# Two half-height products in place of one block-diagonal product in a per-subject channel mix

## The diff under test

The moving operand of a mix is no longer a block-diagonal matrix of 128 rows and 128 columns. Each chunk is two products, one for each sample: the 64 partitions of the sample as rows, all 128 time steps as stationary columns, and the 64 columns of its weights as moving operand. The two alternate, on partitions 0 to 63 and on 64 to 127, and write to different PSUM banks, so that a tile still fills two banks, one for each sample. VectorE's addition of the bias reads the banks in runs of 64 elements and puts them in the old order. The two fills with zeros go, and the mixing weights are held for four tiles at a time instead of for all 16.

```diff
--- before.py
+++ after.py
@@ -126,7 +126,7 @@
         mix_w_loaded = [sem(f"mix_w_loaded{k}") for k in range(G)]
         stored = [sem(f"stored{k}") for k in range(G)]
         number_ready, zeroed, ident_ready = sem("number_ready"), sem("zeroed"), sem("ident_ready")
-        mix_w_zeroed, ones_ready = sem("mix_w_zeroed"), sem("ones_ready")
+        ones_ready = sem("ones_ready")
         subj_ready, bias_hi_ready, bias_split = sem("subj_ready"), sem("bias_hi_ready"), sem("bias_split")
         bias_rows_ready, bias_spread, bias_kept = sem("bias_rows_ready"), sem("bias_spread"), sem("bias_kept")
         cent_turned, cent_hi_ready, cent_split = sem("cent_turned"), sem("cent_hi_ready"), sem("cent_split")
@@ -156,7 +156,7 @@
                     subj_i[0:1, bass.ds(i * PER, PER)], engines=[mybir.EngineType.SP], min_val=0, max_val=S - 1,
                     skip_runtime_bounds_check_because="subjects are indices of the table")
                 for h, subject in enumerate(of_tile):
-                    sp.dma_start(mix_w[h * C:(h + 1) * C, bass.ds(i, 1), h * D:(h + 1) * D].rearrange("c a d -> c (a d)"),
+                    sp.dma_start(mix_w[h * C:(h + 1) * C, k, h * D:(h + 1) * D],
                                  cond_w[bass.ds(subject, 1), :, :].rearrange("a c d -> (a c) d")).then_inc(mix_w_loaded[k], 16)
 
             sp.dma_start(subj_i[:, :], subjects[0, :].partition_broadcast(K)).then_inc(subj_loaded, 16)
@@ -314,10 +314,6 @@
 
             dve.memset(ones_rows[:, :].bitcast(F32), 1.0).then_inc(ones_ready, 1)
             dve.memset(ones_col[:, :], 1.0).then_inc(ones_ready, 1)
-            for h in range(PER):
-                for other in range(PER):
-                    if other != h:
-                        dve.memset(mix_w[h * C:(h + 1) * C, :, other * D:(other + 1) * D], 0.0).then_inc(mix_w_zeroed, 1)
             dve.wait_ge(subj_loaded, 16)
             dve.wait_ge(number_ready, 3)
 
@@ -348,9 +344,10 @@
 
                 dve.wait_ge(mixed, G * g + k + 1)
                 s = k % 2
-                dve.tensor_tensor(y_all[:, bass.ds(g * G + k, 1), :, :].rearrange("p a c r -> p (a c) r"),
-                                  ps_big[:, 2 * s:2 * s + 2, :].rearrange("p a (c r) -> p (a c) r", r=P),
-                                  cond_bias[:, bass.ds(g * (G * P) + k * P, P)].unsqueeze(1).to_broadcast([P, FC, P]),
+                dve.tensor_tensor(y_all[:, bass.ds(g * G + k, 1), :, :].rearrange("p a c (h d) -> p (a c) h d", d=D),
+                                  ps_big[:, 2 * s:2 * s + 2, :].rearrange("p h (c d) -> p c h d", d=D),
+                                  cond_bias[:, bass.ds(g * (G * P) + k * P, P)].rearrange("p (h d) -> p h d", d=D)
+                                  .unsqueeze(1).to_broadcast([P, FC, PER, D]),
                                   ALU.add).then_inc(y_kept, 1)
 
             def lower_odd(i, k, n):
@@ -477,14 +474,16 @@
                                           w_raw[:, n, (QC * q + c) * P:(QC * q + c + 1) * P], ident[:, :])
                     mm.then_inc(w_turned, 1)
 
-            def mix(g, k, chunks=range(FC)):
+            def mix(k, chunks=range(FC)):
 
                 s = k % 2
                 for c in chunks:
-                    mm = pe.matmul(ps_big[:, 2 * s + c // QC, (c % QC) * P:(c % QC + 1) * P],
-                                   x_sb[:, k, c * P:(c + 1) * P],
-                                   mix_w[:, bass.ds(g * G + k, 1), :].rearrange("p a r -> p (a r)"),
-                                   start=True, stop=True)
+                    for h in range(PER):
+                        rows = slice(h * C, (h + 1) * C)
+                        mm = pe.matmul(ps_big[:, 2 * s + h, c * D:(c + 1) * D],
+                                       x_sb[rows, k, c * P:(c + 1) * P],
+                                       mix_w[rows, k, h * D:(h + 1) * D],
+                                       start=True, stop=True)
                 if chunks[-1] == FC - 1:
                     mm.then_inc(mixed, 1)
 
@@ -522,24 +521,23 @@
             pe.wait_ge(ident_ready, 1)
             pe.wait_ge(w_loaded[0], 16)
             turn_weights(0, 0)
-            pe.wait_ge(mix_w_zeroed, PER)
             for k in range(G):
                 pe.wait_ge(mix_w_loaded[k], 16 * PER)
                 if k >= 2:
                     pe.wait_ge(y_kept, k - 1)
                 if k == 0:
                     pe.wait_ge(first_x_loaded, 16)
-                    mix(0, 0, range(FC // 2))
+                    mix(0, range(FC // 2))
                     spread_bias(0)
                     pe.wait_ge(x_loaded[0], 16)
-                    mix(0, 0, range(FC // 2, FC))
+                    mix(0, range(FC // 2, FC))
                     pe.wait_ge(cent_loaded, 16)
                     for c in range(FC):
                         mm = pe.transpose(ps_score_t[:, c * K:(c + 1) * K], cent_raw[:, c * P:(c + 1) * P], ident[0:K, 0:K])
                     mm.then_inc(cent_turned, 1)
                 else:
                     pe.wait_ge(x_loaded[k], 16)
-                    mix(0, k)
+                    mix(k)
                 if k == 3:
                     pe.wait_ge(w_loaded[1], 16)
                     pe.wait_ge(w_split, 2)
@@ -553,7 +551,7 @@
                     pe.wait_ge(mix_w_loaded[k], 16 * PER * g + 16 * PER)
                     pe.wait_ge(y_kept, G * g + k - 1)
                     pe.wait_ge(x_loaded[k], 16 * g + 16)
-                    mix(g, k)
+                    mix(k)
                     if k == 0 or k == 2:
                         turn_scores(2 * g + k // 2 - 1)
                         pe.wait_ge(w_loaded[k // 2], 16 * g + 16)
```

## The computation

```python
# x (32, 64, 1024) f32; subjects (32,) int32; cond_w (32, 64, 64), cond_b (32, 1, 64)
# ffn_w (1024, 1024), ffn_b (1024,), centroids (64, 1024), assignments (1024,)
y = einsum('bct,bcd->bdt', x, cond_w[subjects]) + transpose(cond_b[subjects], (0, 2, 1))
rows = y.reshape(-1, 1024)                        # 2048 rows
dots = softmax(rows @ centroids.T / 0.1, axis=-1)
hits = dots > 0.01
query_sel = any(hits, axis=1)
row_sel = any(hits, axis=0)[assignments]
dense = rows @ ffn_w.T + ffn_b
out = x + where(query_sel[:, None] & row_sel[None, :], dense, 0).reshape(x.shape)
```

## Where the time went without the edit

| | before |
|---|---|
| median time | 246.73 us |
| profiled execution, its own time | 248.15 us |
| its span | 246.3 us |
| granted TensorE clock, mean | 0.996 |
| PE busy | 238.1 us (97%), 1376 instructions |
| PEld busy | 207.9 us (84%) |
| VectorE (DVE) busy | 136.4 us (55%) |
| ScalarE (ACT) busy | 46.6 us (19%) |
| GpSimd (POOL) busy | 39.9 us (16%) |
| mix matmuls (L484), 256 instructions | 31.8 us busy, 277 ns mean |
| addition of the bias to the mix (L351), 16 instructions | 19.5 us busy, 1222 ns mean |
| dense matmuls (L571) | 67% of the chain that ended last |

### Its profile

The page is one execution under the profiler, slowest core; times in us unless marked ns, Lnnn a source line. Parts: engine busy times, 40 slices in busy tenths (PEclk is TensorE's granted clock), DMA queues, the critical chain, the costliest instruction groups (busy, mean ns, idle before and its releaser), DMA issues.

```text
span 246.3 us, 3757 instructions
## 1 busy us (share of the span) xinstructions
PE 238.1 (97%) x1376; PEld 207.9 (84%) x1376; DVE 136.4 (55%) x209; ACT 46.6 (19%) x66; POOL 39.9 (16%) x27
## 2 busy tenths in 40 slices
PE   8797999999999999999999999999999999999993
PEld 7676999999888887898888889888888988888893
DVE  3783999999633217995444435444453543444443
ACT  2464555555212010101101010100101010000000
POOL 4043333333811200300030030003003000000000
PEclk9999999999999999999999999999999999999998
DMA  5787878740300001665331423222131413111112
GB/s 176 224 267 271 267 269 267 267 175 0 128 0 3 0 0 43 205 181 170 128 130 43 135 78 128 69 104 93 77 128 55 158 44 128 43 43 43 43 57 72
DMA packets 13530, 29.00 MB, mean 118 GB/s; under 512 B 3888, under 2 KB 4944, under 8 KB 13520
## 3 DMA queue, kind: packets, MB, share of 16 engines
q1 hardware_dynamic: 13376, 28.59, 34.4%
q0 software_dynamic: 144, 0.28, 0.4%
HBM read 20.47 MB, written 8.39 MB: 117 GB/s over the span
## 4 chain that ended last, share of the span: by engine, by line
PE 90%; SPq 4%; DMA 3%; issue 1%; DVE 1%
PE ps_big L571 67%; PE ps_big L484 9%; PE ps_score_t L497 6%; PE ps_score L571 5%; PE ps_turn L476 3%; DMA w_raw<-ffn_w_dram 3%; SPq L159 2%; DMA subj_i<-subjects_dram 1%; SPq L155 1%; SPq L148 1%; PE ps_score L506 1%; SPq L168 0%; PE ps_score_t L595 0%; PE ps_turn L603 0%; DVE ps_score L421 0%
## 5 line engine op out<-in xcount | busy, mean ns | idle before, releaser
L571 PE MATMUL ps_big<-wt_hi,y_hi 128*128 128x512 f32 (+1 forms) x256 | 96.6, 377 | 0.0
L571 PE MATMUL ps_big<-wt_lo,y_hi 128*128 128x512 f32 (+1 forms) x256 | 96.3, 376 | 0.0
L571 PE MATMUL ps_big<-wt_hi,y_lo 128*128 128x512 f32 (+1 forms) x256 | 96.2, 376 | 0.0
L212 POOL TENSOR_TENSOR y_lo<-y_all,y_hi 128x1024 fp32r<-128x1024 f32 x14 | 33.5, 2391 | 149.3 <-ACT y_hi L259 149.3
L571 PEld LDWEIGHTS ps_big<-wt_hi,y_hi 128*128 128x128 f32 x256 | 48.2, 188 | 9.0 <-issue 0.4
L571 PEld LDWEIGHTS ps_big<-wt_hi,y_lo 128*128 128x128 f32 x256 | 48.2, 188 | 8.9
L571 PEld LDWEIGHTS ps_big<-wt_lo,y_hi 128*128 128x128 f32 x256 | 48.2, 188 | 8.7
L412 DVE TENSOR_TENSOR ps_big<-ps_big,cond_bias 128x512 f32<-128x512 f32 (+1 forms) x24 | 16.0, 666 | 65.2 <-PE ps_big L571 65.2
L259 ACT ACTIVATE y_hi<-y_all 128x1024 fp32r (+1 forms) x28 | 29.6, 1057 | 111.2 <-PE ps_big L571 78.6
L484 PE MATMUL ps_big<-mix_w,x_sb 128*128 (+1 forms) x256 | 31.8, 277 | 1.7 <-issue 1.5
L484 PEld LDWEIGHTS ps_big<-mix_w,x_sb 128*128 128x128 f32 x256 | 30.0, 192 | 2.9 <-issue 2.0
(11 more groups left out here) (58 smaller groups left out, 136.0 us busy)
## 6 DMA issues: line engine op xcount, KB each, us to landing
x_sb<-x_dram SPq DMA_DIRECT2D x27, 512.0 KB, 4.1
out_dram<-x_sb SPq DMA_DIRECT2D x28, 256.0 KB, 2.0
w_raw<-ffn_w_dram SPq DMA_DIRECT2D x8, 512.0 KB, 3.6
out_dram<-x_sb SPq DMA_DIRECT2D x8, 128.0 KB, 1.9
x_sb<-x_dram SPq DMA_DIRECT2D x2, 256.0 KB, 3.6
mix_w<-cond_w_dram SPq DMA_DIRECT2D x32, 16.0 KB, 2.8
cond_bias<-ffn_b_dram SPq DMA_DIRECT2D x1, 512.0 KB, 4.1
y_all<-centroids_dram POOLq DMA_DIRECT2D x1, 256.0 KB, 3.9
```

The costliest lines, as they stand in the source:

```text
L212: eng.tensor_tensor(y_lo[:, :, k, :], y_all[:, bass.ds(i, 1), :, :].rearrange("p a c r -> p (a c) r"), y_hi[:, :, k, :].bitcast(F32), ALU. ...
L571: mm = pe.matmul(product_banks[bank][:, at:at + columns], y[:, c, k, :], w[:, c, first:first + columns], start=(c == 0 and m == 0), stop=( ...
```

## Timing with the edit

New time over old: 1.043, so slower.

The changed kernel takes 257.44 us (median of 2 runs, 257.00 and 257.88) against 246.73 us: ratio 1.043, 95% interval 1.036 to 1.051. It is slower, outside the range that was given (243.0 to 251.5), and on the other side of the 244.6 us forecast.

The account below looks back on a forecast made before the run. VectorE, nearly full in the first stage, was to let little of TensorE's saving through: 0.7 us in six pairs, about 1.5 at the stage's end, some 0.3 in the first pair, so 244.2, taken as 244.6 us; range 243.0 to 251.5.

Parts of the forecast that it names:

- hide behind transfers: First stage, first group: its tiles and the removed fills hide behind transfers, so they add nothing to the gain.
- The overlap: First-stage mixes: if products on the two halves of the partitions overlap, a tile needs 16 x 0.07 us.
- The term of the size: First-stage mixes: a tile takes 1.1 us in place of 1.8; TensorE has 1.4 us less per pair.
- The 0.07 us: Price per half-size mix instruction, from eight instructions with 64 rows and 64 columns: 0.71 us less a last 0.22.
- VectorE as the limit: First stage: VectorE, busy 5.61 of 6.00 us, lets the pair period fall only from 6.58 to about 6.45 us.
- the gain to 2.5 us: First stage: six pairs 0.7 us, end of stage about 1.5, first pair some 0.3; sum 246.7 - 2.5 = 244.2.
- The other side: First-stage mixes: halves don't overlap, a tile takes 2.24 us, 0.45 more, 12 tiles make 252 us; slower by over 2% 0.15.
- Its sum in runs of 64 elements: VectorE's sum in the first stage: reading runs of 64 elements may cost a little, so 244.6 us, not 244.2.

## Afterwards

### Why the prediction was wrong

The prediction was 244.6 us; the change took 257.44 us where the kernel before took 246.73.

**The main cause of the loss: TensorE's clock, about 6 us of 10.** The first group of four tiles was mixed in half-height products at a granted clock of 0.50 (1.2 GHz), from near 8.3 us until about 28.7 us. The kernel before waits as long (1.54 us) ahead of its first mix and then mixes in whole products, and in its trace the clock stays at 1.00 through the whole stage. The second group began at 29.41 us in place of 23.40. With the new products in the first group alone the second group began at 29.46 us and the kernel took 253.7 us where the kernel before took 247.8; with whole products in the first group and the new ones in the rest the clock held and it took 251.4. So the low clock goes with the half-height products of the first group. With whole products put between the new ones, and TensorE's waits in the group filled by them, the clock was 1.0 in four of four runs, and the second group began at 24.92 us although TensorE had 4.2 us more to do; so some 4.5 of the 6 us at least are the clock's. The prediction took the full clock for given and put the first group at nothing, as its tiles "hide behind transfers"; this is the step that failed most. TensorE was "busy" without a gap in the slow stretch, so the busy share did not show it.

What makes the clock fall is open, and it is not simply the half-height products. With the new products in the first group alone it fell inside a wait of 1.76 us, before the first of them had begun. With the wait ahead of the first mix filled it fell in the next one, of 1.31 us. But waits alone do not do it: the kernel before has waits of 1.54 and 1.64 us in this group and kept 1.00. Nor are the 64 rows needed: with the same products over all 128 rows and still 64 moving columns it fell too (0.50 from 10 to 40 us). Nor is a wait needed: with the two halves one after the other, not in turn, it fell near 49 us, when TensorE had been busy since 7.8 us. What is common to the runs in which it stayed down is 64 moving columns back to back behind the fall. And the full clock is not certain without the change either: one of seven executions of the kernel before had a mean clock of 0.975 and took 250.8 us.

The Trainium skill, "TensorE: Matmul & The Clock Gate", Part 1, has the clock go to 4/8 when TensorE has been idle and back to 8/8 when it has been busy. This trace has the two levels, but not that cure: from 12 to 23.5 us TensorE was busy without a gap, nearly all of it in half-height mixes, and the clock did not come back.

**The second cause: 0.63 us in each of six pairs, 3.8 us.** At full clock a pair of tiles took 7.21 us for 6.58. The prediction had 32 starts at 0.07 us each and two at a time, so 1.1 us a tile in place of 1.8. The overlap was right: alternating, the matmuls in flight change by two, and without alternation a tile took 3.39 us in place of 2.00. The term of the size was wrong. A start of a product with 64 moving columns takes 0.100 us on one half of the partitions and 0.110 us over all of them, what one with 128 columns took (0.112), so two overlapping halves cost a start of 0.112 us, exactly that of the whole product they replace: 16 starts before, 16 pairs of starts after. So the gain of 0.7 us a tile was nothing. The 0.07 us came from eight transposes of the same shape. They were a different operation, one instruction for each where an f32 product takes two, and nothing in the trace before showed that they stood for it. The score products in that trace pointed the other way, as a start with 256 moving columns took 0.12 us there, hardly more than the 0.112 us with 128:

```profile
34.76 0.28 PE L497 MATMUL ps_score_t<-y_lo,cent_parts 128*128 128x256 f32 x1
34.88 0.28 PE L497 MATMUL ps_score_t<-y_hi,cent_parts 128*128 128x256 f32 x1
```

What the products of 64, 128 and 256 columns have in common is a stationary operand of 128 columns, loaded anew for each. That this loading sets the price of a start is a guess; no run varied it, and the eight transposes load as many columns in less time (138 ns in the mean, for 192).

The Trainium skill, "TensorEngine Tiling (Array Packing)", Performance Considerations, warns against taking a tiling factor from a dimension that is already small, for the overhead of each matmul. The runs point the same way: with the rows the change halved the moving columns too, and that gave 0.110 for 0.112 us. That an overhead of each matmul is the reason was not isolated by a run.

The 0.63 us themselves are at the edges of the mixes. From the start of a mix to the next instruction behind it took 1.93 us for 1.79 and 1.71; the score transposes behind it 0.27 for 0.22, the weight transposes 0.97 for 0.87, the scores 2.11 for 1.99. These differences add up to the 0.63 us. All of them lie where 128-row work meets 64-row work, and they belong to it: with the 64-column products taken over all 128 rows the last three were 0.22, 0.87 and 2.00 us again. The prediction had no term for this. The Trainium skill, "TensorEngine Tiling (Array Packing)", Key Properties, says that changing the tiling mode drains TensorE. The later starts at the edges agree; that it is this drain was not isolated by a run.

**VectorE as the limit.** The prediction held the gain to 2.5 us because VectorE is nearly full in this stage. There was no gain to limit: VectorE waited 0.57 us a pair for TensorE where it had waited 0.12. Whether it would have been the limit was not tested. Its sum in runs of 64 elements took 1.22 us as before.

**The other side.** The prediction's way to a slower kernel was that the halves would not overlap, 252 us. They overlap, and it was slower all the same. What it lacked was the clock: at full clock, with the start of a pair as measured, the loss is 3.8 us, about 250.5 us, inside the range that was given. The run with whole products in the first group, whose clock held, lost 3.6 us.

### What to carry to other kernels

Splitting a small product over two halves of the partitions brought nothing here, as each half had half the moving columns as well: the overlap only paid back the doubled number of instructions, and the edges between 64-row and 128-row work were a loss. Whether halves that keep the moving columns of the whole would gain was not run. Take the price of a start from instructions of the same operation and precision, not from transposes of the same shape, and look at the granted clock beside the busy share, above all where the new work stands alone after a wait.

### What the runs showed of the hardware that I had not expected

- TensorE at 1.2 GHz for some 20 us while busy without a gap, with 64-column f32 products back to back; in two runs the fall itself came in a wait (of 1.76 and of 1.31 us), not in the products; when the halves did not alternate it fell in the later stage too, with mean clocks from 0.819 to 0.91.
- An f32 product's start takes 0.110 us with 64 moving columns and 0.112 us with 128, over 128 rows.
- Two products on partitions 0 to 63 and 64 to 127, issued in turn, start together each 0.112 us; issued one half after the other, a start takes 0.100 us.
- Going from 128-row to 64-row work and back cost 0.63 us for the two mixes of a pair; with the same 64-column products over 128 rows the instructions around the mixes took what they took before.
